# Tokens kept 69 rows by batch, and a token table with indirect loads for the expert tiles

## The diff under test

The tokens stay as 69 rows by batch. Normalized rows and residual rows are written to two tensors in HBM by group; the residual rows are read back as packed tiles of 128. Instead of scattering rows, the kernel makes a table: for each of the 2 x 9 token tiles a 128x128 matrix that marks which lane a token goes to, times a 128x50 matrix that holds its number and gate in its tile's column; 18 products add up to the token and gate of every lane of the 25 tiles. GpSimd loads rows by the table (25 indirect reads into SBUF), which a copy then places where TensorE reads them. The router's work comes earlier among the shared steps, the first routed expert's splits are all done ahead of the table, and indirect loads and seven of the 25 additions stand among the other splits.

```diff
--- before.py
+++ after.py
-    slots_d = nc.dram_tensor("slots", [TILES * P, XW], F32).ap()
+    xn_d = nc.dram_tensor("normalized_tokens", [T + P, D], F32).ap()
+    base_d = nc.dram_tensor("residual_tokens", [T, D], F32).ap()
...
 # SyncE
-            sp.dma_start(slots_d.rearrange("(t p) w -> p t w", p=P),
-                         zero[:, :, :].to_broadcast([P, TILES, XW])).then_inc(slots_init, 16)
...
             for g in range(NG):
-                sp.wait_ge(a_h2, g + 1)
-                for i in PAIRS[g]:
...
-                        sp.dma_start(h2f[HALF * w:HALF * (w + 1), n, :], h[0:HALF, 2 * i + w, :]).then_inc(f_in[n], 16)
-                for b in range(GB * g, GB * (g + 1)):
-                    sp.dma_start(h2r[REST * b:REST * (b + 1), :], h[HALF:SEQ, b, :]).then_inc(r_in, 16)
+                rows = slice(GT * g, GT * (g + 1))
+                sp.wait_ge(f_normed, g + 1)
+                sp.dma_start(xn_d[rows, :].rearrange("(b s) d -> s b d", s=SEQ), hn2[:, g % 2, :, :]).then_inc(xn_out[g % 2], 16)
+                sp.wait_ge(f_base, g + 1)
+                sp.dma_start(base_d[rows, :].rearrange("(b s) d -> s b d", s=SEQ),
+                             h[:, GB * g:GB * (g + 1), :]).then_inc(base_kept, 16)
...
+            def place_rows(t):
+                sp.wait_ge(rows_in[t % 2], 16 * (t // 2 + 1))
+                if t >= 2:
+                    sp.wait_ge(x_tr, t - 1)
+                sp.dma_start(xg[:, t % 2, :], xy_all[:, t, :]).then_inc(x_in[t % 2], 16)
...
 # GpSimd
+            pool.wait_ge(a_v, NG)
+            pool.wait_ge(a_rope, NG)
+            piece(1, 0)
+            piece(1, 1)
             flat_root(2)
-
-            pool.wait_ge(a_h2, NG)
-            for n in range(NBUF_FLAT):
-                pool.wait_ge(f_in[n], 32 * (2 * NG // NBUF_FLAT))
-            pool.wait_ge(r_in, 16 * NB)
-            piece(1, 0)
+            piece(1, 2)
+            piece(1, 3)
             flat_root(3)
-            flat_root(4)
-            for n in range(1, 4):
-                piece(1, n)
-
-            pool.wait_ge(slots_init, 32)
-            pool.wait_ge(r_slots, 1)
-            for i in range(NT):
-                for k in range(2):
-                    pool.indirect_dma_start(
-                        slots_d, bass.IndirectOffsetOnAxis(ap=slot_i[0:ROWS[i], k, i:i + 1].bitcast(U32), axis=0),
-                        hx[0:ROWS[i], i, :], None).then_inc(slots_out, 16)
             for n in range(4, 8):
                 piece(1, n)
-            for x in range(2, NX):
-                for part in range(2):
-                    prepare_half(x, part)
-            pool.wait_ge(base_out, 16 * (2 * NSG + NB))
-            pool.wait_ge(r_additions, 1)
-            for t in range(TILES):
...
+            def gather_rows(t0, t1):
+                for t in range(t0, t1):
+                    if t >= 2:
+                        pool.wait_ge(rows_in[t % 2], 16 * (t // 2))
+                    pool.indirect_dma_start(
+                        xy_all[:, t, :], None, xn_d,
+                        bass.IndirectOffsetOnAxis(ap=dest[:, t:t + 1].bitcast(U32), axis=0)).then_inc(rows_in[t % 2], 16)
+
+            def add_rows(t0, t1):
+                for t in range(t0, t1):
+                    if t >= 1:
+                        pool.wait_ge(y_out, pool.value_load(additions[0:1, t:t + 1], min_val=16, max_val=16 * TILES))
+                        pool.sem_inc(rows_free, 1)
+                    pool.wait_ge(y_ready, t + 1)
+                    pool.indirect_dma_start(out, bass.IndirectOffsetOnAxis(ap=dest[:, t:t + 1].bitcast(U32), axis=0),
+                                            xy_all[:, t, :], None, compute_op=ALU.add).then_inc(y_out, 16)
+
+            pool.wait_ge(r_table, 1)
...
+            gather_rows(0, 2)
+            prepare_half(2, 0)
+            gather_rows(2, 3)
+            prepare_half(2, 1)
+            gather_rows(3, 6)
+            prepare_half(3, 0)
+            gather_rows(6, 8)
+            prepare_half(3, 1)
+            gather_rows(8, 10)
+            prepare_half(4, 0)
+            gather_rows(10, 12)
+            prepare_half(4, 1)
+            gather_rows(12, FREE_ROWS)
+            pool.wait_ge(base_out, 16 * (NSG + 1))
+            gather_rows(FREE_ROWS, FREE_ROWS + 1)
+            pool.wait_ge(r_additions, 1)
+            add_rows(0, 4)
+            t = FREE_ROWS + 1
+            for x in range(RING + 1, NX):
+                for part in range(2):
+                    prepare_half(x, part)
+                    n = min(t + (4 if x == RING + 1 else 2), TILES)
+                    gather_rows(t, n)
+                    t = n
+                if x < NX - 1:
+                    add_rows(x - 1, x)
+            add_rows(NX - 2, TILES)
...
 # TensorE
+            te.wait_ge(w_ready, 4)
+            te.wait_ge(a_rope, NG)
+            shared_up(0, 2)
             attention_probs(NG - 1)
             attention_out(NG - 1)
-            flat_transposes(NG - 2)
-            te.wait_ge(w_ready, 4)
-            te.wait_ge(f_lo, 2 * (NG - 1))
-            shared_up(0, 3)
+            flat_transposes(2)
+            shared_up(2, 3)
             te.wait_ge(pads, 1)
             shared_steps(3, 5)
             router(0)
+            flat_transposes(3)
+            shared_steps(5, 6)
             router(1)
-            flat_transposes(NG - 1)
-            shared_steps(5, 6)
-            flat_transposes(NG)
-            shared_steps(6, 8)
             router(2)
             router_turn()
-            shared_steps(8, 11)
+            shared_steps(6, 10)
...
-            shared_steps(11, NSG * KF)
+            shared_steps(10, TABLE_AT)
+
+            te.wait_ge(r_told, 1)
+            for n in range(2 * NT):
+                r = ROWS[n % NT]
+                last = nc.tensor.matmul(ps[:, 6, TABLE:TABLE + 2 * TILES], in_lane[0:r, n, :],
+                                        told[0:r, n, :, :].rearrange("p a t -> p (a t)"),
+                                        start=n == 0, stop=n == 2 * NT - 1)
+            last.then_inc(r_table_mm, 1)
+            shared_steps(TABLE_AT, NSG * KF)
...
 # VectorE, after the slots
+            link(v.tensor_tensor(above[:, :, :], slot[:, :].unsqueeze(2).to_broadcast([P, TO, TILES]),
+                                 tile_from[:, :].unsqueeze(1).to_broadcast([P, TO, TILES]), ALU.is_ge))
+            link(v.tensor_reduce(turn_count[:, :], above[:, :, :], AX.X, ALU.add))
...
+            shared_parts(11, 12)
...
+            v.tensor_tensor(told[:, :, 0, :], in_tile[:, :, :], mark[:, :].unsqueeze(2).to_broadcast([P, TO, TILES]), ALU.mult)
+            v.tensor_tensor(told[:, :, 1, :], in_tile[:, :, :],
+                            rsm[:, 3:5, :].rearrange("p k n -> p (k n)").unsqueeze(2).to_broadcast([P, TO, TILES]), ALU.mult)
+            shared_parts(12, 13)
+            v.tensor_tensor(in_lane[:, :, :], lanes[:, :].unsqueeze(1).to_broadcast([P, TO, P]),
+                            lane[:, :].unsqueeze(2).to_broadcast([P, TO, P]), ALU.is_equal).then_inc(r_told, 1)
+            shared_parts(13, TABLE_AT)
+
+            dve.wait_ge(r_table_mm, 1)
+            v.tensor_copy(gate[:, :], ps[:, 6, TABLE + TILES:TABLE + 2 * TILES])
+            v.tensor_scalar(dest[:, :], ps[:, 6, TABLE:TABLE + TILES], small[:, S_SPARE:S_SPARE + 1], None,
+                            ALU.add).then_inc(r_table, 1)
```

More of the change, by code:

```diff
@@ L57 @@
 NX = NE + 1
+GROUPS_OF = [-(-min(SN * (q + 1), T) // GT) for q in range(NSG)]
+FREE_ROWS = 13
 S_VALID, S_RANK, S_THR, S_TILE = 0, NT, NT + NE, NT + NE + CAP
 S_TOK = S_TILE + TILES
-S_ONE = S_TOK + NT + 1
+S_SPARE = S_TOK + NT
+S_ONE = S_SPARE + 1
 NSMALL = S_ONE + NE
@@ L97, in fusion_layer @@
         tend_int = sb("tend_int", [1, NE], I32)
-        slot_i = sb("slot_i", [P, 2, NT], I32)
         rw = sb("rw", [P, KD, NE])
         rws = sb("rws", [P, 2, KD, NE], F32R)
[L101 to L105, removed]
-        token = sb("token", [P, NT])
-        row_at = sb("row_at", [P, TILES])
-        row_of = sb("row_of", [P, 1])
+        st2 = sb("st2", [SEQ, NG, GB, 6])
+        mv2 = sb("mv2", [SEQ, NG, GB, 2])
+        rs2 = sb("rs2", [SEQ, NG, GB])
+        nb2 = sb("nb2", [SEQ, NG, GB])
+        sp2 = sb("sp2", [SEQ, NG, GB])
+        token = sb("token", [P, NT])
+        slot = sb("slot", [P, 2 * NT])
+        lane = sb("lane", [P, 2 * NT])
+        mark = sb("mark", [P, 2 * NT])
+        turn_count = sb("turn_count", [P, 2 * NT])
+        lanes = sb("lanes", [P, P])
+        tile_from = sb("tile_from", [P, TILES])
         gate = sb("gate", [P, TILES])
-        junk = sb("junk", [P, 2, 2])
         dest = sb("dest", [P, TILES], I32)
@@ L117, in fusion_layer @@
         turning.close()
-        xg = sb("xg", [P, 2, XW])
         xgT = sb("xgT", [P, 2, 2, KD, P], F32R)
         hg = sb("hg", [P, 2, F])
+        xg = sb("xg", [P, 2, D])
         before_y = ExitStack()
-        base = sb("base", [P, NT, D], where=before_y)
```

(179 more changed lines are left out.)

182 lines of the change are left out of this document (46 added, 136 removed).

## The computation

```python
h = h + attn(layernorm(h))                       # 16 x 69 x 256, one head
x = layernorm(h)
probs = softmax(x @ router_w)                    # 8 experts
top_k_prob, top_k_idx = top_k(probs, 2)
gates = einsum('bsk,bske->bse', top_k_prob, one_hot(top_k_idx))
for e in range(8):
    routed += gates[..., e] * (gelu(x @ routed_up[e]) @ routed_down[e])      # 256 -> 1024 -> 256
out = gelu(x @ shared_up) @ shared_down + routed + x
```

## Where the time went without the edit

| | |
|---|---|
| time, median of 3 | 374.7 us |
| the profiled execution's own time | 374.93 us |
| its span | 373.1 us |
| TensorE busy | 312.1 us (84%) |
| VectorE busy | 184.9 us (50%) |
| ScalarE busy | 143.9 us (39%) |
| GpSimd busy | 205.3 us (55%) |
| share of the chain that ended last: GpSimd, TensorE, DMA, VectorE | 35%, 15%, 15%, 12% |
| largest pieces of that chain: weight splits (L369, L370), output additions, slot scatters (L479) | 27%, 12%, 5% |

### Its profile

The page is one execution under the profiler, slowest core; times in us unless marked ns, Lnnn a source line. Parts: engine busy times, 40 slices in busy tenths (PEclk is TensorE's granted clock), DMA queues, the critical chain, the costliest instruction groups (busy, mean ns, idle before and its releaser), DMA issues.

```text
span 373.1 us, 6861 instructions
## 1 busy us (share of the span) xinstructions
PE 312.1 (84%) x2031; PEld 274.9 (74%) x2032; DVE 184.9 (50%) x461; ACT 143.9 (39%) x313; POOL 205.3 (55%) x150
## 2 busy tenths in 40 slices
PE   1687587897868897899649999999999999999950
PEld 1455356786737787899539899998999989999840
DVE  3145836966752546532744546854458333323310
ACT  2366621544445662343204343423434334343300
POOL 1123210923502700678998998989999555654431
PEclk9989968996977999999969999999999999999995
DMA  7944029040141031225363554344540353544222
GB/s 238 201 162 148 14 76 307 7 143 14 23 138 33 0 114 44 72 103 146 101 206 129 156 195 157 127 141 150 197 160 14 59 70 56 68 60 55 30 28 28
DMA packets 21561, 38.89 MB, mean 104 GB/s; under 512 B 2928, under 2 KB 18119, under 8 KB 19239
## 3 DMA queue, kind: packets, MB, share of 16 engines
q0 software_dynamic: 7056, 24.46, 24.0%
q1 hardware_dynamic: 13910, 13.74, 13.5%
q10 hardware_dynamic: 576, 0.47, 0.4%
HBM read 26.73 MB, written 10.18 MB: 99 GB/s over the span
## 4 chain that ended last, share of the span: by engine, by line
POOL 35%; PE 15%; DMA 15%; issue 14%; DVE 12%; ACT 4%; POOLq 3%; SPq 1%; DVEq 0%
POOL ring L370 19%; DMA out_tokens<-y_all,dest 12%; POOL ring L369 8%; POOL slots L479 5%; PE ps L716 3%; PE ps L819 2%; POOLq L494 2%; PE ps L820 2%; PE ps L821 2%; POOL stage L359 2%; DMA h2f<-h 2%; ACT xT L522 1%; PE ps L869 1%; PE ps L780 1%; DVE ast L1047 1%
## 5 line engine op out<-in xcount | busy, mean ns | idle before, releaser
L370 POOL TENSOR_TENSOR ring<-stage,ring 128x512 fp32r<-128x512 f32 (+1 forms) x30 | 84.9, 2830 | 2.5
L497 POOL DMA_INDIRECT out_tokens<-y_all,dest x25 | 39.1, 1565 | 40.1 <-DMA out_tokens<-y_all,dest 21.0
L819 PE MATMUL ps<-ring,hgT 128*128 x200 | 58.3, 292 | 2.1 <-DVE y_all L1345 1.5
L1336 DVE TENSOR_TENSOR hgT<-ps,hgT 128x512 fp32r<-128x512 f32 x50 | 32.2, 686 | 49.7 <-ACT hgT L682 49.6
L821 PE MATMUL ps<-ring,hgT 128*128 x200 | 56.3, 281 | 0.0
L820 PE MATMUL ps<-ring,hgT 128*128 x200 | 56.2, 281 | 0.0
L674 ACT ACTIVATE hg<-ps 128x512 f32<-128x512 f32 x50 | 29.9, 598 | 48.6 <-PE ps L821 48.6
L819 PE MATMUL ps<-ring,xgT 128*128 x100 | 42.0, 420 | 0.8 <-PE ps L869 0.5
L369 POOL TENSOR_SCALAR ring<-stage 128x512 fp32r<-128x512 f32 (+1 forms) x30 | 36.6, 1221 | 10.4 <-DMA h2r<-h 8.9
L821 PE MATMUL ps<-ring,xgT 128*128 x100 | 39.8, 398 | 0.0
L819 PEld LDWEIGHTS ps<-ring,hgT 128*128 128x128 f32 x200 | 37.8, 189 | 2.5 <-issue 2.5
(11 more groups left out here) (176 smaller groups left out, 618.8 us busy)
## 6 DMA issues: line engine op xcount, KB each, us to landing
stage<-in_w_up POOLq DMA_DIRECT2D x9, 1024.0 KB, 5.2
stage<-in_w_dn POOLq DMA_DIRECT2D x9, 1024.0 KB, 5.6
slots<-zero SPq DMA_DIRECT2D x1, 3262.5 KB, 13.0
xg<-slots SPq DMA_DIRECT2D x25, 130.5 KB, 2.1
xp<-in_patches SPq DMA_DIRECT2D x5, 324.0 KB
h2f<-h SPq DMA_DIRECT2D x16, 64.0 KB, 2.0
ring<-in_tok_w SPq DMA_DIRECT2D x1, 768.0 KB, 6.6
out_tokens<-base SPq DMA_DIRECT2D x4, 192.0 KB
```

Of the source, the lines that this page charges most:

```text
L370: return nc.gpsimd.tensor_tensor(lo, stage[:, part, c0:c1], hi.bitcast(F32), ALU.subtract)
L497: pool.indirect_dma_start(out, bass.IndirectOffsetOnAxis(ap=dest[:, t:t + 1].bitcast(U32), axis=0), y_all[:, t, :], None, compute_op=ALU.a ...
L819: nc.tensor.matmul(o, a[0], b[0], start=n == 0, stop=False)
L1336: v.tensor_tensor(hgT[:, c, 1, 4 * half:4 * half + 4, :], ps[:, turned_bank + half, :].rearrange("p (k t) -> p k t", k=4), hgT[:, c, 0, 4 ...
```

## Measured

Run time went up by 8.9%.

The changed kernel takes 407.6 us (median of 10 runs, 404.8 to 410.3) against 374.5 us (10 runs, 371.7 to 375.9): the ratio is 1.089, 95% interval 1.085 to 1.093. It is 8.9% slower, and 407.6 us lies far above the predicted range of 366 to 384 us. Executions of one kernel differ by up to about 2%, so the times given here are medians.

A forecast was written before the change was run, and what follows sets the result against it. GpSimd bounds, TensorE just behind: table 153 + gathers 32 + splits 106 + additions 20 = 311; plus 55.6 final additions and 6.8 tail = 373.4; plus 1.8 and about 1 of waits: 376 us, 8 in 10 between 366 and 384.

The forecast's parts named there:

- GpSimd's order of work: Whole kernel: GpSimd sets the end, TensorE only just behind; its loads, splits and additions give 376 us.
- The table's time: Before GpSimd's loads: after five more shared steps and a chain of VectorE operations, the table ends at 153 us.
- The splits' start: GpSimd after the table: fourteen half-expert splits stay 106 us; with gathers and seven additions they end at 311 us.
- The gathers: Added to GpSimd: 25 at a scatter's 1.28 us, 32 us, plus about a microsecond waiting for the one two before.
- Additions among the splits and at the end: GpSimd: seven between splits cost 20 us in all; the remaining 18 stay a chain of 55.6 us.
- The fifth expert's weights: Behind fourteen gathers and four additions, they come about 15 us after TensorE could use them, eating its head start.
- TensorE's head start: At the experts' start: the 6.5 us wait for first gathered rows goes; TensorE can begin about 15 us earlier.

## Afterwards

### Why the prediction was wrong

The prediction said 376 us, with GpSimd's order of work as the limit and TensorE just behind. Measured were 407.6 us against 374.5 before, 33.1 us more. From 201.7 us on GpSimd's order did set the pace, as said. Two waits in front of that point were missed, and with them about 20 of the 33 us.

**Main cause of the measured outcome.** About 20 us of the loss come from two stalls of VectorE: one ahead of GpSimd's loads and splits, where it waits for residual rows on their way through HBM, and one beside them, where small instructions of the router take as long as GpSimd's. With both moves (the residual rows made earlier, and the tile tables worked out before GpSimd's large splits) and nothing else moved, the changed kernel took 388.0 us instead of 407.6. The other 13 us are more than covered by GpSimd's 25 indirect loads, which cost more than the 18 scatters they replace (22.7 us from first start to last end): with both moves and the loads left out (the experts then work on other tokens, with equal work) the kernel took 360.3 us, below the 374.6 us of the kernel before.

**The table's time: the step that failed.** The prediction put the end of the table at 153 us, from five shared steps and a chain of VectorE operations. The first indirect load started at 166.2 us. It put at nothing the new way of the residual rows through HBM: ScalarE made the last rows only at 135 us, the last write took 10.1 us behind two others in its queue, the read 3.3 us, and VectorE, whose order has the first residual addition ahead of the table, stood 16.1 us. With the rows made earlier alone, the load started at 155.1 us and the kernel took 396.4 us, 11.2 less. The prediction had counted the packing copies that go, and not the round trip that comes.

**The splits' start: missed too.** The prediction took the 14 half splits as 106 us without a gap. But the third routed expert's split waits until the shared expert is done, and it could start only at 201.7 us. About 11 us of that came from the stall above (with the rows made earlier alone it started at 190.7 us), and about 10 us from VectorE's tables of tiles, which now stood beside the first large splits. There, four instructions that take 0.2 to 0.4 us took 2.0 to 4.4 us each and ended with GpSimd's instruction; TensorE waited 4.9 and 4.0 us behind them, and GpSimd 8.6 us for TensorE. With only these tables moved ahead of the splits, they took 0.2 to 0.4 us again, GpSimd's wait was gone, and the kernel took 397.6 us, 10.0 less. The trace of before had the same sign: one of these instructions took 3.98 us there, beside a split that ended at 189.23 us, and the next one 0.17:

```profile
185.29 3.98 DVE L1325 SCALAR_TENSOR_TENSOR ytab<-small,rtab 1x25 f32<-1x25 f32 x1
189.30 0.17 DVE L1327 TENSOR_TENSOR ytab<-ytab 1x25 f32<-1x25 f32 x1
```

By the Trainium skill (SBUF — State Buffer, "Who interferes with whom") VectorE and GpSimd share one pair of SBUF ports, which one of them holds for a whole instruction while the other blocks, when VectorE's instruction has two SBUF inputs or is in a two-port mode. The trace of the changed kernel agrees: the slow forms with two inputs (128x200 and 1x25) and the two slow tensor-scalar forms ended with a split instruction of GpSimd, while a tensor reduce, which the section says can't contend, took 0.36 us beside one, as it did beside an idle GpSimd.

**The gathers: right in kind, too small.** They were sized at 32 us by the scatters' 1.28 us and one microsecond of waits. A gather is as long as that (start to start 1.3 us), but on its two semaphores each waits for the landing of the one two before, which shows in the rows of three or four: 9.9 us in three waits. From the first load to the end of the last split it took 174.3 us; less the 8.6 us wait, 20 us of additions and 106 us of splits, that leaves some 40 us for the loads. With four semaphores instead of two, on top of both moves, the kernel took 383.9 us instead of 388.0.

**Additions among the splits and at the end: right.** Sized at 20 us for seven; the first four took 12.2 us and the three lone ones 2 to 3 us each, and the final 18 took 55.9 us from first to last start, against 55.6 predicted.

**The fifth expert's weights: right in size, but not without effect.** They were said to come 15 us after TensorE could use them. TensorE waited 13.2 us for them, and 4.8 us more for the sixth expert's, up to 305.0 us. From there the chain that ended last runs over TensorE's tiles to this addition:

```profile
353.10 1.57 POOL L492 DMA_INDIRECT out_tokens<-xy_all,dest  x1 [2.99 <-DMA out_tokens<-xy_all,dest]
354.98 1.55 POOL L492 DMA_INDIRECT out_tokens<-xy_all,dest  x1 [0.30 <-DVE xy_all L1373]
```

It starts 1.88 us after the one before it, where additions that waited for nothing come 1.86 us apart. So GpSimd's own way (splits to 340.5 us, then additions) and TensorE's way, late by those weights, arrive there together, and neither can be called the only limit of that stretch.

**TensorE's head start: wrong.** It was said to begin the experts about 15 us earlier, for want of its 6.5 us wait for the first gathered rows. That wait was read wrongly: in the trace of before it ends at 191.5 us, with the third tile, whose load stood in SyncE's order behind sixteen small stores to the output (182.7 to 188.6 us).

```profile
191.51 0.69 PE L692 MATMUL ps<-mats,xg 128*128 128x128 f32 x2 [6.51 <-DMA xg<-slots]
```

The head start did not come either: the first tile was finished at 217.4 us instead of 204.7, and with both moves at 194.0.

**Sum.** The prediction had the splits end at 311 us. Plus 13.2 for the table, 8.6 for the wait on the shared expert and about 8 for longer gathers (some 40 us instead of 32), that is 341; measured were 340.5. The gathers' 8 us are what is left over in this sum, and not a measurement of their own.

### What to carry to other kernels

Where data takes a new way through HBM, follow it to its first reader and see what stands behind that reader in its engine's order: here a 10.1 us write and a 3.3 us read held up all that VectorE does, and making the data sooner took 11.2 us off. Small VectorE work beside long GpSimd instructions can take as long as those instructions (here 4.4 us for 0.2 us of work); put it where GpSimd is idle, or where nobody waits. Here the engine that sets the end paid 1.3 us for every load whose descriptors it wrote, so moving work from scatters to gathers on that engine has to be counted one by one, with the waits on the semaphores that pace them.

### What the runs showed of the hardware

- A VectorE instruction on 25 elements of one partition took 4.37 us beside a 128x2048 split of GpSimd and 0.17 us without it; its recorded length includes the blocked time, so it looks like a slow instruction and not like a wait. The 25 scalings of a tile from PSUM took 482 to 487 ns each in every trace, splits or not.
- Writes of 276 KB from 69 partitions, in packets of 1 KB, kept the 16 DMA engines about a fifth busy and moved about 70 GB/s; three of them, issued between 131.0 and 135.2 us, had landed at 145.3.
- An indirect load of 128 rows of 1 KB held GpSimd for 0.97 us, an indirect addition of the same size for 1.56 us.
